# A recommendation tower: all ten small fields of the first step by one-hot products, row numbers issued between the first tables, and layer 2 of the last tile output chunk by output chunk in two banks

## The edit

1. The fifth unit of step 0 joins `FIRST_ORDER`, so that the first step has ten units. The fifth quad of tiles 0 and 1 is gone: two gathers, two transposes and one copy in each of the two tiles. In its place come one unit of 32 matmuls, its eight one-hot fills (six on VectorE, two on ScalarE), one load of row numbers and one copy.
2. TensorE's order in the first step changes: the quads of tile 1 stand one unit each apart and come earlier, and the last unit of step 1 comes after the products of tile 1. ScalarE and VectorE follow.
3. ScalarE's queue issues only the first load of row numbers at the start; the next three go to SyncE's queue, one behind each of the first three table chunks.
4. For the last tile, layer 2 runs all four input chunks for one output chunk and then for the other, each into a bank of its own (`ps_g`), with one activation behind each; layer 3 takes each half as it comes.

```diff
--- before.py
+++ after.py
@@ -44,15 +44,11 @@
 assert NOH % UNIT == 0 and OH_P * KT == OH_ROWS and OH_P <= P and NG % QF == 0
 
 PIECES = ((0, OH_P // 16 * 16), (OH_P // 16 * 16, OH_P))
-
-FIRST_UNITS = 4
-FIRST_NQ = NQ + 1
 RING = 8
-assert UNIT * (UNITS - FIRST_UNITS) <= QF
-
-FIRST_ORDER = ((0, 0), (1, 0), (0, 1), (0, 2), (1, 1), (0, 3), (1, 2), (1, 3), (1, 4))
-
-FIRST_PLACES = (3, 4, 5, 0, 1, 2, 3, 4, 5)
+
+FIRST_ORDER = ((0, 0), (1, 0), (0, 1), (0, 2), (1, 1), (0, 3), (0, 4), (1, 2), (1, 3), (1, 4))
+
+FIRST_PLACES = (2, 3, 4, 5, 0, 1, 2, 3, 4, 5)
 
 AHEAD = 4
 
@@ -78,9 +74,7 @@
 def quads_of(tile):
 
     quads = [(1 + QF * k, QF) for k in range(NQ)]
-    if tile < 2:
-        quads.append((NV + UNIT * FIRST_UNITS, UNIT * (UNITS - FIRST_UNITS)))
-    elif tile == TILES - 1:
+    if tile == TILES - 1:
         quads[-1:] = [(NG - QF + 1, QF - 1), (NG, 1)]
     return quads
 
@@ -171,6 +165,8 @@
         h1_made = sem("h1_made")
         w2_done = sem("w2_done")
         h2_made = sem("h2_made")
+        w2_last = sem("w2_last")
+        h2_last = sem("h2_last")
         w3_done = sem("w3_done")
         y_made = sem("y_made")
         y_out = sem("y_out")
@@ -262,6 +258,10 @@
                 return ps_o[0][:].rearrange("p a b -> p (a b)")[:, TILE * n:TILE * (n + 1)]
             return (ps_o[1], ps_t[0])[n // 2][:, n % 2, 0:TILE]
 
+        def last_h2(n):
+
+            return ps_g[n][:, 0:TILE]
+
         def gram_of(h):
             return gram[0:P].rearrange("p s j g -> p (s j) g")[:, :, BANKG * h:BANKG * (h + 1)]
 
@@ -284,7 +284,7 @@
                     f = SLOT_OF[quad_slot(tile, k) + i]
                     nc.gpsimd.indirect_dma_start(
                         out=rows[m % RING][:, i, :], out_offset=None,
-                        in_=gathered[GATHERED.index(f)] if f in GATHERED else oh_tables[OH_FIELDS.index(f)],
+                        in_=gathered[GATHERED.index(f)],
                         in_offset=bass.IndirectOffsetOnAxis(ap=idx[:, m, i:i + 1], axis=0),
                     ).then_inc(rows_in[m % RING], 16)
 
@@ -352,13 +352,15 @@
                 a = STEP * (STEPS - 1) + TILE * u
                 sp.dma_start(out.rearrange("b o -> o b")[:, a:a + TILE], y_sb[HALF_P * u:HALF_P * u + 1, :]).then_inc(y_out, 16)
 
-            sp.dma_start(idx[:, 0:FIRST_NQ, :], ids_g[:, 0:FIRST_NQ, :]).then_inc(idx_in[0], 16)
+            sp.dma_start(idx[:, 0:NQ, :], ids_g[:, 0:NQ, :]).then_inc(idx_in[0], 16)
             for n in range(AHEAD):
                 load_chunk(n)
+                if n + 1 < AHEAD:
+                    load_ids(*FIRST_ORDER[n + 1])
             load_ids(*FIRST_ORDER[4])
             load_ids(*FIRST_ORDER[5])
             load_chunk(4)
-            sp.dma_start(idx[:, FIRST_NQ:, :], ids_g[:, FIRST_NQ:, :]).then_inc(idx_in[1], 16)
+            sp.dma_start(idx[:, NQ:, :], ids_g[:, NQ:, :]).then_inc(idx_in[1], 16)
             load_x(0)
             load_chunk(5)
             load_chunk(6)
@@ -368,6 +370,7 @@
             load_chunk(8)
             load_ids(*FIRST_ORDER[8])
             load_chunk(9)
+            load_ids(*FIRST_ORDER[9])
             for dst, src in ((b1_sb, b1), (b2_sb, b2), (w3_sb, w3)):
                 sp.dma_start(dst[:], src).then_inc(small_in, 16)
             load_x(1)
@@ -479,12 +482,17 @@
                                                 ACT.Relu, bias=b2_sb[:, n:n + 1])
                 last.then_inc(h2_made, 1)
 
+            def last_layer2():
+                act.wait_ge(w3_done, STEPS)
+                for n in range(N2):
+                    act.wait_ge(w2_last, n + 1)
+                    nc.scalar.activation(h2[:, n, TILE:], last_h2(n), ACT.Relu, bias=b2_sb[:, n:n + 1]).then_inc(h2_last, 1)
+
             def keep_x(t):
                 act.wait_ge(x_in[t % 2], 16 * (t // 2 + 1))
                 nc.scalar.copy(x_of(t), xs[t % 2][:].rearrange("p (u s g) -> p u s g", s=S4, g=GROUPS)).then_inc(x_kept, 1)
 
-            for t, o in FIRST_ORDER[:4]:
-                act.dma_start(ids_b[:, ids_at(t, o)], ids_oh[t, o].partition_broadcast(P)).then_inc(ids_in[ids_at(t, o)], 16)
+            act.dma_start(ids_b[:, ids_at(0, 0)], ids_oh[0, 0].partition_broadcast(P)).then_inc(ids_in[ids_at(0, 0)], 16)
             act.wait_ge(consts_made, 2)
             nc.scalar.activation(row_act[:], row_i[:], ACT.Abs).then_inc(row_act_made, 1)
             act.wait_ge(row_act_made, 1)
@@ -512,24 +520,24 @@
             chunk(7)
             make(0, 3)
             keep_unit(1, 1)
+            keep_quad(1, 0)
+            chunk(8)
+            make(0, 4)
+            keep_unit(0, 3)
+            keep_quad(1, 1)
+            chunk(9)
             make(1, 2)
-            keep_unit(0, 3)
-            keep_quad(0, 4)
-            chunk(8)
-            keep_quad(1, 0)
+            keep_unit(0, 4)
+            keep_quad(1, 2)
             make(1, 3)
             keep_unit(1, 2)
             keep_gram(0)
-            chunk(9)
-            keep_quad(1, 1)
+            keep_quad(1, 3)
             make(1, 4)
             keep_unit(1, 3)
-            keep_quad(1, 2)
+            keep_gram(1)
             make(2, 0)
             keep_unit(1, 4)
-            keep_quad(1, 3)
-            keep_quad(1, 4)
-            keep_gram(1)
             act.wait_ge(small_in, 48)
             for t in range(1, STEPS - 1):
                 a, b = 2 * t, 2 * t + 1
@@ -592,7 +600,7 @@
                 act.dma_start(to, src).then_inc(z_in[1], 16)
             tail_layer2(0)
             tail_layer1(1)
-            tail_layer2(1)
+            last_layer2()
 
         @block.vector
         def _(dve):
@@ -676,21 +684,21 @@
             makes_of(5, 0, 3)
             chunk(7)
             makes_of(5, 3, DVE_FILLS)
-            makes_of(6, 0, DVE_FILLS)
-            makes_of(7, 0, 2)
+            chunk(8)
+            makes_of(6, 0, 3)
+            chunk(9)
+            makes_of(6, 3, DVE_FILLS)
+            makes_of(7, 0, DVE_FILLS)
+            makes_of(8, 0, 2)
             keep_bank(0, 0)
-            makes_of(7, 2, 4)
+            makes_of(8, 2, 4)
             keep_bank(0, 2)
-            chunk(8)
-            makes_of(7, 4, DVE_FILLS)
-            makes_of(8, 0, 2)
-            chunk(9)
-            makes_of(8, 2, DVE_FILLS)
-            makes(2, 0, 3)
+            makes_of(8, 4, DVE_FILLS)
+            makes_of(9, 0, 4)
             keep_bank(1, 0)
-            makes(2, 3, 5)
+            makes_of(9, 4, DVE_FILLS)
             keep_bank(1, 2)
-            makes(2, 5, BUFS)
+            makes(2, 0, BUFS)
             for t in range(1, STEPS - 1):
                 a, b = 2 * t, 2 * t + 1
                 makes(t + 1, BUFS, 4 * FILLS)
@@ -838,6 +846,25 @@
                                                 skip_group_check=True)
                 last.then_inc(w2_done, 1)
 
+            def last_layer2():
+
+                for h in range(2):
+                    pe.wait_ge(gram_kept[h], GBANKS // 2 * TILES)
+                for n in range(N2):
+                    for c in range(N1):
+                        pe.wait_ge(h1_made, N1 * STEPS + c + 1)
+                        last = nc.tensor.matmul(last_h2(n), w2_sb[:, c, P * n:P * (n + 1)], h1[:, c, TILE:],
+                                                start=c == 0, stop=c == N1 - 1, skip_group_check=True)
+                    last.then_inc(w2_last, 1)
+
+            def last_layer3():
+                pe.wait_ge(y_made, STEPS)
+                for n in range(N2):
+                    pe.wait_ge(h2_last, n + 1)
+                    last = nc.tensor.matmul(ps_l[1][HALF_P:HALF_P + 1, 0, 0:TILE], w3_sb[:, n:n + 1], h2[:, n, TILE:],
+                                            start=n == 0, stop=n == N2 - 1, skip_group_check=True)
+                last.then_inc(w3_done, 1)
+
             def outputs(us):
 
                 for n in range(N2):
@@ -867,18 +894,17 @@
             unit(0, 2)
             quad(0, 3)
             unit(1, 1)
+            quad(1, 0)
             unit(0, 3)
-            quad(0, 4)
-            quad(1, 0)
+            quad(1, 1)
+            unit(0, 4)
+            quad(1, 2)
             unit(1, 2)
             products(0)
-            quad(1, 1)
+            quad(1, 3)
             unit(1, 3)
-            quad(1, 2)
+            products(1)
             unit(1, 4)
-            quad(1, 3)
-            quad(1, 4)
-            products(1)
             pe.wait_ge(small_in, 48)
             for t in range(1, STEPS - 1):
                 a, b = 2 * t, 2 * t + 1
@@ -928,8 +954,8 @@
             tail_layer2(0)
             tail_z(1)
             tail_layer3(0)
-            tail_layer2(1)
-            tail_layer3(1)
+            last_layer2()
+            last_layer3()
 
 
 def kernel(**inputs):
```

## The program it belongs to

```python
# B=2048 items, F=26 fields, D=128; tables of 1,000 (ten fields), 1,250, 12,500 or 125,000 rows
e = stack([tbl_f[ids[:, f]] for f in range(26)], axis=1)          # (2048, 26, 128)
combined = concatenate([e, r_dense_x[:, None, :]], axis=1)        # (2048, 27, 128)
interact = einsum('bfd,bgd->bfg', combined, combined)
z = interact[:, TRIU_I, TRIU_J]                                   # 351 pairs of different vectors
h = concatenate([z, r_dense_x], axis=1)                           # 479 columns
h = maximum(h @ W_top1 + b_top1, 0)                               # 512
h = maximum(h @ W_top2 + b_top2, 0)                               # 256
y = h @ W_top3                                                    # (2048, 1)
```

## The kernel as it stood

| | |
|---|---|
| time, median of 3 runs | 502.48 us (497.64 to 504.43) |
| profiled execution, its own time | 504.59 us |
| its span | 502.8 us |
| PE busy | 383.5 us (76%), 4052 instructions |
| PEld busy | 348.4 us (69%) |
| DVE busy | 228.6 us (45%) |
| ACT busy | 153.9 us (31%) |
| POOL busy | 249.4 us (50%), 267 instructions |
| mean granted TensorE clock | 0.860 |
| chain that ended last | PE 63%, issue 18%, another core or an unknown queue 6%, DVE 5%, DMA 3% |

### Its profile

One profiled execution on the slowest core, in us unless ns is written; L12 is line 12 of the kernel. 1 busy time (PEld: TensorE's weight loads), 2 busy tenths in 40 slices (PEclk: granted clock), 3 DMA queues, 4 the chain that ended last, 5 costly groups with the idle time before them and its releaser, 6 DMA issues.

```text
span 502.8 us, 9630 instructions
## 1 busy us (share of the span) xinstructions
PE 383.5 (76%) x4052; PEld 348.4 (69%) x4052; DVE 228.6 (45%) x345; ACT 153.9 (31%) x268; POOL 249.4 (50%) x267
## 2 busy tenths in 40 slices
PE   2763296829987698939989598958979497938996
PEld 2752295829886696929977496948968496927985
DVE  6841183608353382627636193726735193501010
ACT  4821192705442222302322132302232132313232
POOL 5777443654636264563636356473637456470000
PEclk9975597958989598967989599987989699967999
DMA  8982111542323141322314132331314131221210
GB/s 207 257 204 54 33 34 33 159 139 79 80 64 94 30 122 38 103 65 58 91 46 113 31 96 69 84 85 59 95 40 116 33 84 48 81 67 53 57 38 17
DMA packets 31457, 40.89 MB, mean 81 GB/s; under 512 B 16911, under 2 KB 23903, under 8 KB 31414
## 3 DMA queue, kind: packets, MB, share of 16 engines
q1 hardware_dynamic: 22259, 22.45, 16.6%
q0 software_dynamic: 8320, 17.06, 13.3%
q10 hardware_dynamic: 835, 0.77, 0.7%
HBM read 32.88 MB, written 7.36 MB: 80 GB/s over the span
## 4 chain that ended last, share of the span: by engine, by line
PE 63%; issue 18%; another core or an unknown queue 6%; DVE 5%; DMA 3%; ACT 2%; POOL 1%; ACTq 0%; SPq 0%; DVEq 0%
PE ps_o L730 25%; PE ps_g L775 17%; PE ps_l L799 7%; PE ps_t L760 5%; DVE onehot L612 4%; PE ps_l L825 4%; PE ps_l L801 2%; DMA rows<-tbl,idx 2%; POOL rows L285 1%; ACT emb L442 1%; PE ps_l L845 1%; DMA idx<-ids_g 1%; DMA turn<-gram 1%; DVE gram L630 1%
## 5 line engine op out<-in xcount | busy, mean ns | idle before, releaser
L285 POOL DMA_INDIRECT rows<-tbl,idx x260 | 248.6, 956 | 213.5 <-PE ps_t L760 114.2
L612 DVE TENSOR_SCALAR onehot<-ids_b,row_of 125x513 fp32r<-125x513 int16 x284 | 192.3, 741 | 68.2 <-remote 32.4
L730 PE MATMUL ps_o<-onehot,tab 125*128 125x256 f32 x1216 | 162.6, 290 | 15.9 <-issue 15.7
L730 PEld LDWEIGHTS ps_o<-onehot,tab 125*128 125x128 f32 x1216 | 153.8, 195 | 17.2 <-issue 17.1
L775 PE MATMUL ps_g<-emb 128*54 128x54 f32 x2048 | 96.8, 253 | 72.6 <-issue 67.2
L775 PEld LDWEIGHTS ps_g<-emb 128*54 128x54 f32 x2048 | 84.4, 168 | 86.8 <-issue 79.4
L435 ACT COPY emb<-ps_o 128x512 f32<-128x512 f32 x39 | 31.0, 795 | 172.6 <-remote 121.9
L630 DVE COPY gram<-ps_g 128x432 f32<-128x432 f32 x32 | 19.4, 608 | 135.3 <-PE ps_g L775 85.4
L760 PE MATMUL ps_t<-ident,rows 128*128 128x128 f32 x260 | 41.7, 285 | 13.6 <-issue 10.1
L442 ACT COPY emb<-ps_t 128x512 f32<-128x512 f32 (+2 forms) x67 | 43.1, 664 | 13.3 <-remote 10.7
L799 PE MATMUL ps_l<-z,w_sb 117*128 117x256 f32 x168 | 43.6, 388 | 3.6 <-issue 3.6
(11 more groups left out here) (32 smaller groups left out, 83.8 us busy)
## 6 DMA issues: line engine op xcount, KB each, us to landing
turn<-gram SPq DMA_DIRECT2D x62, 91.1 KB
ids_b<-ids_oh SPq DMA_DIRECT2D x35, 129.0 KB
stage<-tbl SPq DMA_DIRECT2D x10, 448.0 KB
rows<-tbl,idx POOLq DMA_INDIRECT x260
z<-turn SPq DMA_DIRECT2D x64, 40.5 KB
turn<-gram SPq DMA_DIRECT2D x62, 21.1 KB
xs<-x SPq DMA_DIRECT2D x8, 128.0 KB
z<-turn SPq DMA_DIRECT2D x45, 4.5 KB
```

The costliest lines, as they stand in the source:

```text
L285: nc.gpsimd.indirect_dma_start(out=rows[m % RING][:, i, :], out_offset=None, in_=gathered[GATHERED.index(f)] if f in GATHERED else oh_tabl ...
L612: nc.vector.tensor_scalar(onehot[n % BUFS][0:OH_P, 0:FILL].rearrange("p (a b) -> p a b", a=RUNS), ids_b[0:OH_P, ids_at(t, o), :, 0:RUN], r ...
L730: last = nc.tensor.matmul(ps_o[n % 2][:, j, :], tab[0:OH_P, UNIT * o + j, part, h, :], onehot[m % BUFS][0:OH_P, STEP * j:STEP * (j + 1)], ...
```

## Forecast, written ahead of the run

The prediction took TensorE's slow issue during long gather runs, more than its work, to bound the first step. Its terms, 4 - 1 + 4 - 8 - 2 - 0.4, gave about -3 us: 499 us, between 490 and 509.

## On the chip

The kernel now needs 1.3% less time.

The kernel after takes 494.99 us (median of 28 runs, 491.19 to 501.71), the kernel before 501.47 us in the same comparison (496.48 to 506.65). The ratio is 0.9872, with a 95% interval of 0.9849 to 0.9896: a gain of 1.3%, about 6.4 us. The profiled executions of both kernels (504.59 us and 499.21 us) are among their slow runs, and the ratio compares only the fast runs of both.

A forecast was written before the change was run, and what follows sets the result against it.

The forecast's parts named there:

- slow issue under long runs of gathers: First step, about 116 us: TensorE is held back less by work than by slow issue during long unbroken gather runs.
- the first slow stretch: First step: GpSimd has 44 gathers instead of about 40 before first blocking, so this stretch ends about 4 us later.
- the two later slow stretches: First step, some 17 us together: earlier tile 1 quads put gathers mostly under one-hot units, saving 6 to 9 us.
- the 8 us of the sum: First step: the sum's term for time saved in the later slow stretches, expected at 6 to 9 us.
- waits around the late tables: First step: about 2 us of these waits saved.
- the added unit: First step: one more unit of 32 matmuls adds 4.03 us on TensorE's path.
- the terms of the forecast (4 - 1 - 8 - 2): First step: unit adds 4 us; four transposes removed save 1, later slow stretches 8, late-table waits 2.
- the new loads of row numbers: First step: loads behind the tables bring the second and third chunk about 1 us sooner, hidden behind the slow stretch.
- the tail gives 0.4 us: Tail: one activation of the pair, 0.3 us of 0.63 us, and half the last matmuls leave the path.
- The way to the other side: First step: earlier gathers join the first run, slow issue lasts 9 us longer, about 511 us; no chance of its own.

## Looking back

### Why the gain came, and why it was larger than predicted

The main cause is the new order of the first step. With all ten units by products but the quads and products of tile 1 in the old places, the kernel took 1.0043 of the time before (0.9995 to 1.0091); with them in the new places 0.9872 (0.9849 to 0.9896). So the tenth unit alone brings no gain, and the order is worth about 1.7%. The other parts are small: the old fields and order with the new loads and the new tail took 0.9975 (0.9947 to 1.0004), and the change with the old loads of row numbers took 0.986 (0.9812 to 0.9908), the same as with the new ones.

TensorE issues slowly, one to five matmuls and then a gap of up to 2.4 us, when GpSimd has issued gathers for some time without a pause. This was tried. With GpSimd held to three quads ahead, and nothing changed on TensorE, TensorE ran 238 matmuls in the first 58 us in place of 108. With the kernel before and gathers kept out of the products of tile 1, those took 4.8 us in place of 16.8 us, and the slow stretch came back 10 us later under a run of 16 gathers; the time stayed near that of before (0.9958). So it does not pay to spare these products alone: the gathers come in one run later.

The traces show where the time goes between the start of the fifth unit of the first step, which is unit (1, 1), and layer 1. Each column is one execution; the waits are the idle times of TensorE, and a wait for a table that the profile calls "issue" is counted with the tables:

| us | kernel before | ten units, old order | kernel after |
|---|---|---|---|
| unit (1, 1) starts at | 60.03 | 64.64 | 64.30 |
| layer 1 starts at | 130.06 | 130.27 | 123.14 |
| between | 70.03 | 65.63 | 58.84 |
| slow issue | 15.9 | 5.3 | 3.6 |
| waits for table chunks | 0.7 | 5.8 | 4.9 |
| waits for copies by ScalarE and VectorE | 2.4 | 2.6 | 0.0 |
| the rest, TensorE at work | 51.0 | 51.9 | 50.3 |

The tenth unit in the old order already takes 10.6 us of slow issue away, but it pays for that with 5.1 us more of waits for tables, with its own work and with a start 4.6 us later. The new order then takes another 6.8 us off the stretch, in four parts: 1.7 us of slow issue, 0.9 us of table waits, 2.6 us of waits for copies, since a unit now stands between the last quad of tile 1 and its products, and 1.5 us in which TensorE's work itself is shorter. Slow issue and waits go with a lower granted clock, which makes this work longer: from 95 to 110 us the clock was 0.75 in the kernel before and 1.00 in the kernel after. The products of tile 1 show slow issue and clock together: 16.8 us before, 11.4 us with ten units in the old order, 5.1 us in the new one.

How the gathers are spread fits this. In the kernel before, three quads are transposed between 92.4 and 97.4 us, just ahead of the products of tile 1, and 12 gathers go in one run, from 95.3 to 110 us. In the new order the quads of tile 1 stand one between each two units and come earlier. Its second long run, 12 gathers, falls between 67.5 and 84.6 us, where the last table chunks are still being prepared: TensorE waits for those anyway (3.16 us before one unit, which starts 0.1 us after the subtraction that makes its table), and three subtractions on VectorE stretch a gather each from 0.94 us to 1.6 to 2.0 us. From there until layer 1 nearly all its gathers go in runs of four. In the old order with ten units GpSimd stood still for 12.9 us in that same stretch, and had a run of eight under the products instead.

That the order brings the gain, and that slow issue goes with unbroken gathers, is shown. How the gain of the order divides is read from one execution of each kernel, and that the spread of the gathers brings the part in slow issue is argued: a kernel with the new order and a long run of gathers put back into it was not run, nor one with the old order and a unit put between the last quad and the products, nor the new order with the old fields.

Point by point, against the forecast of 499 us (measured 494.99 us, 1.3% in place of 0.7%):

- That slow issue under long runs of gathers, and not work, holds the first step back: right. With the shorter lead of GpSimd alone, layer 1 of the first step started 27.5 us earlier.
- That the first slow stretch would cost about 4 us more, since 44 gathers in place of 40 fit in front of GpSimd's first stop: the size came out, but the reason did not. Unit (1, 1) starts at 64.30 us against 60.03 us before, 4.3 us later, and so it is in the other traces with the lead of eight quads: 60.0 to 61.0 us in three kernels with nine units, 64.3 to 65.2 us in four with ten. But GpSimd had 36 gathers, not 44, before it first stood still, at 50.4 us. It may run eight quads ahead of TensorE and had issued nine, so it acted on one transposed quad only, although the trace has the transposes of the second at 22.16 us. In kernels that are the same up to that point the number differs, 34 or 40 with nine units and 36 or 40 with ten, so it does not set the 4 us. What does stays open.
- That 6 to 9 of some 17 us of the two later slow stretches would be saved, by freeing the products of tile 1: this is the step that failed, by its size. The products of tile 0 went from 11.5 us to 5.4 us and those of tile 1 from 16.8 us to 5.1 us, 17.8 us together, twice the 8 us of the sum. The products of tile 0, which the forecast did not name, gave 6.1 us of it, and those of tile 1 gave 11.7 us.
- That about 2 us of waits around the late tables would be saved too: wrong in its sign. They rose from 0.7 us (1.5 and 1.9 us in two other kernels with nine units) to 4.9 us in this stretch. This miss hid a part of the other one.
- That the added unit costs 4.03 us: too little. It took 5.55 us (from 81.36 us), behind the longest wait for a table and at a granted clock of 0.70 from 81.3 to 86.9 us; 4.03 us was the time of a unit at 1.00.
- The sum of it: from the start of unit (1, 1) to layer 1 it is 58.8 us (64.30 to 123.14) in place of 70.0 us (60.03 to 130.06), 11.2 us less, where the terms of the forecast (4 - 1 - 8 - 2) gave 7. Less the 4.3 us at the start this leaves 6.9 us at layer 1, and 5.4 us in the spans at the end; over many runs it is 6.4 us.
- That the new loads of row numbers would be hidden: right. The second chunk's copy starts at 9.47 us in place of 10.34 us, and the time is the same with the old loads.
- That the tail gives 0.4 us: right, 0.49 us (2.92 us in place of 3.41 us).
- The way to the other side, gathers released earlier joining the first run, did not come: GpSimd stood still for 5.10 us at 50.4 us, much as the 5.14 us before.

### What to carry to other kernels

Where TensorE's idle time is ended by "issue", look at what another engine does without a pause in the same stretch, and try it by changing only that engine's lead; here that moved the first step by 27.5 us. A lead that is shorter everywhere gave most of that back in the last step, which has nothing to hide the gathers behind, and a hold at one place only moved the slow stretch behind it. What paid here, taken together, was to place the consumers that release the producer (the transposes that release the gathers) one between each two long blocks of work, and to keep a block of work between the last of them and the stage that needs its copy. And when a wait seems gone, add up the others in the same stretch: here 12 us less of slow issue came with 4 us more of waits for tables.

### What the runs showed of the hardware

Slow issue goes with the length of a run of gathers, not with their number. I grouped the gathers of the kernel before into runs (less than 1 us between two) and added up the issue idle from the start of each to 6 us behind its end, or to the next run:

| length of the run | runs | gathers | issue idle of TensorE |
|---|---|---|---|
| under 6 us | 21 | 81 | 3.8 us |
| 6 to 11 us | 7 | 56 | 16.6 us |
| 11 to 16 us | 7 | 83 | 54.9 us |
| 52.4 us | 1 | 40 | 21.7 us |

The 81 gathers in short runs go with 3.8 us, 83 in runs of 11 to 16 us with 54.9 us. A long run need not bring it: the run of 12 gathers from 67.5 to 84.6 us in the kernel after, three of them stretched by subtractions, goes with 4.9 us of issue idle, and these are the two waits for tables.

In such a stretch the other engines act late on TensorE's work. In the kernel after, the last matmul of unit (1, 0) is recorded before 20.6 us, and ScalarE's copy of it is this row of the timeline:

```profile
53.87 0.78 ACT L438 COPY emb<-ps_o 128x512 f32<-128x512 f32 x1 [25.51 <-remote]
```

It waited for 25.51 us, until 3.4 us after GpSimd's last gather of the run had ended (50.42 us). GpSimd itself went on at 55.52 us, though what it waited for, the second quad's transposes, is recorded at 22.16 us:

```profile
22.16 0.66 PE L768 MATMUL ps_t<-ident,rows 128*128 128x128 f32 x4 [1.63 <-DMA rows<-tbl,idx]
...
55.52 0.94 POOL L285 DMA_INDIRECT rows<-tbl,idx  x1 [5.10 <-remote]
```

The granted clock falls as well: in the kernel after it was 1.00 (2.4 GHz) up to 25 us, 0.50 (1.2 GHz) from 40 to 55 us, while single matmuls came with gaps of 1 to 2.4 us, and 0.63 on the mean from 55 to 65 us. What lies between GpSimd's gathers and TensorE's slow issue is not settled here. The place in the program isn't it: the same TensorE instructions ran at full pace when GpSimd alone was held. The Trainium skill, "Runtime: NRT & Kernel Launch", section "Instruction fetch mechanics", has the instructions fetched ahead in blocks by a queue of the sequencer's own, mostly hidden; whether the gathers disturb that fetch no run here shows.

A gather is held up by VectorE's subtraction of two inputs in the on-chip memory. With the shorter lead of GpSimd, the gather at 30.88 us took 1.76 us beside the subtraction at 30.60 us, in place of 0.94 us. It ended 0.8 us after the subtraction, and so did the three stretched gathers of the kernel after between 67.5 and 84.6 us (the one at 80.11 us took 1.96 us and ended at 82.07 us, the subtraction at 81.25 us). A gather that had begun 0.5 us before a subtraction, at 64.26 us in the kernel after, took its usual 0.95 us. The Trainium skill, "SBUF — State Buffer", section "Who interferes with whom", says that VectorE's two-input operations contend with GpSimd's reads for a pair of ports; the trace agrees, if it is the read of the gather's row numbers that waits, which no run here tries.
